# Attention in a fused block: probabilities times values in 32-column blocks, normalised in token order

## What was changed

- The values' blocks have 32 columns a head instead of 128: two heads of a pair have their 8 values and one column of ones in adjoining places. A product writes 32 partitions of the accumulator instead of 128; the four pairs of a half take partitions 0, 32, 64 and 96, and both heads of a unit lie in different column groups of the array, with the order of keys and heads interleaved (`weigh`).
- `weigh` runs later: units 0 and 1 in unit 4, 2 and 3 in unit 5, 4 in unit 6, 5 in unit 7, and the last two in the next step as before. The ring of probabilities has 8 places instead of 4.
- Normalisation: ScalarE copies the bank, four transposes bring tokens to partitions, VectorE takes one reciprocal of 32 sums per partition and one multiplication, two transposes bring features back, and ScalarE copies them out. The four reciprocals of 64x128 and their multiplications are gone, as is the early half in the last step.
- The expert stage's tiles no longer share the values' memory. Two warming products before the last `finish` are gone.

```diff
-RING = 4
+RING = 8
+TILE = 32
+WEIGH = {4: (0, 1), 5: (2, 3), 6: (4,), 7: (5,)}
-        vst = sb("vst", [P, 2, TT, H, P])
+        vst = sb("vst", [P, 2, TT, H, TILE])
-        rec = sb("rec", [P // 2, 2 * T])
+        rec = sb("rec", [P, 2 * H])
+        nat = sb("nat", [P, T])
+        def head_of(slot):
+            return 8 * (slot // 8) + 2 * (slot % 4) + slot // 4 % 2
+        def pairs_of(a, first, apart, n):
+            return bass.AP(a.tensor, a.offset + first, [list(a.ap[0]), [2 * TILE, TT * H // 2], [apart, 2], [1, n]])
-        late, used = vst[:].rearrange("p a t h c -> p (a t h c)"), 0
+        late, used = sb("late", [P, RING3 * (ROW + 2 * D) + 2 * HK * P]), 0
...
+        def out_of_bank(act, b):
+            act.wait_ge(av_pe, UNITS * (b + 1))
+            wait(act, turned_pe, b)
+            act.activation(avs[:], AV, ACT.Copy).then_inc(av_sb, 1)
+        def attended(act, b):
+            act.wait_ge(back_pe, b + 1)
+            wait(act, fin_pe, b)
+            act.activation(attnT[:], AV[:, 0:T], ACT.Copy).then_inc(attn_ok, 1)
...
                     if u == 1 and has(i - 1) and has(i):
-                        b = i - 1
-                        act.wait_ge(av_pe, UNITS * (b + 1))
-                        wait(act, attn_ok, 4 * b)
-                        act.activation(avs[:], AV, ACT.Copy).then_inc(av_sb, 1)
+                        out_of_bank(act, i - 1)
                     if falls(i, u, B, 1):
-                        act.wait_ge(av_pe, UNITS * B)
-                        act.activation(avs[:, T:2 * T], weighted(B - 1)[:, 1], ACT.Copy).then_inc(av_sb, 1)
+                        out_of_bank(act, i - 1)
+                        attended(act, i - 1)
...
+                    if u == 3 and has(i - 1) and has(i):
+                        attended(act, i - 1)
...
         def weigh(pe, b, par, u):
             n = UNITS * b + u
             pe.wait_ge(mask_ok, 2 * n + 2)
             if u == 0:
-                wait(pe, av_sb, b)
+                wait(pe, attn_ok, b)
                 pe.wait_ge(v_sb, b + 1)
-            for j in range(2):
-                h = 2 * u + j
-                out = weighted(b)[:, h // 8]
-                pe.matmul(out, vst[:, par, 0, h, :], probs[:, u % RING, T * j:T * j + T], start=(h % 8 == 0),
-                          stop=False, skip_group_check=True)
-                ins = pe.matmul(out[:, P:T], vst[:, par, 1, h, :], probs[:, u % RING, 2 * T + P * j:2 * T + P * j + P],
-                                start=False, stop=(h % 8 == 7), skip_group_check=True)
+            first = T * (u // 4)
+            for key, (at, n, from_) in enumerate(((0, T, 0), (P, P, 2 * T))):
+                for j in range(2):
+                    slot = 2 * u + j
+                    q = TILE * (slot % 4)
+                    ins = pe.matmul(AV[q:q + TILE, first + at:first + T], vst[:, par, key, head_of(slot), :],
+                                    probs[:, u, from_ + n * j:from_ + n * j + n], start=(slot < 4 and key == 0),
+                                    stop=(slot >= 12 and key == 1), skip_group_check=True)
             ins.then_inc(av_pe, 1)
+        def turn_weighted(pe, b):
+            pe.wait_ge(av_sb, b + 1)
+            for t in range(TT):
+                for r in range(2):
+                    at = P * (2 * t + r)
+                    ins = pe.transpose(AV[:, at:at + P], avs[:, T * r + P * t:T * r + P * t + P], ident[:])
+            ins.then_inc(turned_pe, 1)
+        def turn_back(pe, b):
+            pe.wait_ge(nat_ok, b + 1)
+            for t in range(TT):
+                ins = pe.transpose(AV[:, P * t:P * t + P], nat[:, P * t:P * t + P], ident[:])
+            ins.then_inc(back_pe, 1)
...
-                    if u >= 2 and has(i):
-                        weigh(pe, i, par, u - 2)
+                    if u in WEIGH and has(i):
+                        for unit in WEIGH[u]:
+                            weigh(pe, i, par, unit)
...
                     if u == 1 and has(i - 1) and not has(i):
-                        keep_warm(WARM_FINISH)
+                        turn_weighted(pe, i - 1)
+                        turn_back(pe, i - 1)
                         finish(pe, i - 1)
...
+                    if u == 2 and has(i - 1) and has(i):
+                        turn_weighted(pe, i - 1)
+                    if u == 3 and has(i - 1) and has(i):
+                        turn_back(pe, i - 1)
...
-        def sums_inverse(dve, b, c):
-            dve.wait_ge(av_sb, b + 1 if c < 2 or has(b + 1) else b + 2)
-            dve.reciprocal(rec[:, P * c:P * c + P], avs[P // 2:P, P * c:P * c + P]).then_inc(rec_ok, 1)
-        def normalize(dve, b, c):
-            dve.wait_ge(rec_ok, 4 * b + c + 1)
-            wait(dve, fin_pe, b)
-            n, at = c // 2, P * (c % 2)
-            dve.tensor_tensor(attnT[64 * n:64 * n + 64, at:at + P], avs[0:P // 2, P * c:P * c + P],
-                              rec[:, P * c:P * c + P], ALU.mult).then_inc(attn_ok, 1)
+        def normalize(dve, b):
+            dve.wait_ge(turned_pe, b + 1)
+            wait(dve, nat_ok, b)
+            of = AV.rearrange("p (n c) -> p n c", c=TILE)
+            dve.reciprocal(rec[:].rearrange("p (n g) -> p n g", g=2), of[:, :, 2 * DH:2 * DH + 2]).then_inc(rec_ok, 1)
+            dve.wait_ge(rec_ok, b + 1)
+            dve.tensor_tensor(nat[:].rearrange("p (n g d) -> p n g d", g=2, d=DH),
+                              of[:, :, 0:2 * DH].rearrange("p n (g d) -> p n g d", g=2),
+                              rec[:].rearrange("p (n g d) -> p n g d", g=2, d=1).broadcast_to([P, H, 2, DH]),
+                              ALU.mult).then_inc(nat_ok, 1)
...
                         if has(i - 2):
                             choose(dve, i - 2, 2 * u - 2)
-                        sums_inverse(dve, i - 1, u - 1)
+                        if u == 3:
+                            normalize(dve, i - 1)
                         if has(i - 2) and 2 * u - 1 < CHOICES:
                             choose(dve, i - 2, 2 * u - 1)
-                        normalize(dve, i - 1, u - 1)
```

More of the change, by code:

```diff
@@ L25 @@
 WARM_MAXIMA = 2
-WARM_FINISH = 2
 WARM_EXPERTS = 6
@@ L139, in build @@
         AV = PS[:, 6, :]
-        def blocks(a, first):
-            return bass.AP(a.tensor, a.offset + first, [list(a.ap[0]), [P * H // 2, 2 * TT], [P + DH, H // 2], [1, DH]])
+        def head_of(slot):
+            return 8 * (slot // 8) + 2 * (slot % 4) + slot // 4 % 2
+        def pairs_of(a, first, apart, n):
+            return bass.AP(a.tensor, a.offset + first, [list(a.ap[0]), [2 * TILE, TT * H // 2], [apart, 2], [1, n]])
         MISC = PS[:, 7, :]
@@ L226, in build @@
             "rec_ok", "attn_ok", "fin_pe", "x2_ok", "vst_ok"))
+        turned_pe, nat_ok, back_pe = sem("turned_pe"), sem("nat_ok"), sem("back_pe")
         av_sb, nbias_ok = sem("av_sb"), sem("nbias_ok")
@@ L303, in falls @@
             return isinstance(i, int) and (i, u) == (step, unit)
[L305 to L310, removed]
         def due(i, u, par, unit, last_but_one, last):
@@ L476, in _ @@
                         wait(act, av_pe, n - RING + 1)
-                        act.activation(probs[:, u % RING, :], EX[u % 2][:, 0:CHUNK],
+                        act.activation(probs[:, u, :], EX[u % 2][:, 0:CHUNK],
                                        ACT.Exp, scale=SCALE).then_inc(exp_ok, 1)
@@ L505, in _ @@
                         wait(act, av_pe, UNITS * (b - 1))
-                        act.activation(blocks(vst[:, 1 - par], 0),
-                                       MISC[:, 0:T].rearrange("p (n h d) -> p n h d", n=2 * TT, h=H // 2),
+                        act.activation(pairs_of(vst[:, 1 - par], 0, TILE + DH, DH),
+                                       MISC[:, 0:T].rearrange("p (n h d) -> p n h d", n=TT * H // 2, h=2),
                                        ACT.Copy).then_inc(v_sb, 1)
@@ L559, in mask @@
         def mask(pool, n, u):
-            p = probs[:, u % RING, :]
+            p = probs[:, u, :]
             pool.wait_ge(exp_ok, n + 1)
@@ L585, in _ @@
             for n in range(2):
-                pool.memset(blocks(vst[:, n], P // 2), 1.0).then_inc(vst_ok, 1)
+                pool.memset(pairs_of(vst[:, n], 2 * DH, TILE + 1, 1), 1.0).then_inc(vst_ok, 1)
             for c in range(4):
@@ L712, in scores @@
             for j in range(2):
-                pe.matmul(EX[u % 2][:, T * j:T * j + T], ks[:, par, 2 * u + j, 0:P],
-                          qs[:, par, 2 * u + j, :], start=True, stop=True)
+                h = head_of(2 * u + j)
+                pe.matmul(EX[u % 2][:, T * j:T * j + T], ks[:, par, h, 0:P], qs[:, par, h, :], start=True, stop=True)
             for j in range(2):
-                ins = pe.matmul(EX[u % 2][:, 2 * T + P * j:2 * T + P * j + P], ks[:, par, 2 * u + j, P:T],
-                                qs[:, par, 2 * u + j, P:T], start=True, stop=True)
+                h = head_of(2 * u + j)
```

(4 more changed lines are left out.)

## The computation

```python
def mla_attention(x, Wq, Wdkv, Wuk, Wuv, Wo, ln_g, ln_b):
    b, t, _ = x.shape                                   # t = 256, N_HEADS = 16, HEAD_DIM = 8
    q = (x @ Wq.T).reshape(b, t, N_HEADS, HEAD_DIM).transpose(0, 2, 1, 3)
    latent = layernorm(x @ Wdkv.T, ln_g, ln_b)
    k = (latent @ Wuk.T).reshape(b, t, N_HEADS, HEAD_DIM).transpose(0, 2, 1, 3)
    v = (latent @ Wuv.T).reshape(b, t, N_HEADS, HEAD_DIM).transpose(0, 2, 1, 3)
    q = apply_rope(q)
    k = apply_rope(k)
    scores = jnp.einsum('bhqd,bhkd->bhqk', q, k) / np.sqrt(HEAD_DIM)
    scores = jnp.where(causal, scores, -jnp.inf)
    attn = jax.nn.softmax(scores, axis=-1)
    out = jnp.einsum('bhqk,bhkd->bhqd', attn, v).transpose(0, 2, 1, 3).reshape(b, t, D_MODEL)
    return out @ Wo.T
```

## Baseline

| what | value |
|---|---|
| time, median of 3 | 389.64 us (388.64 to 399.01) |
| span of the profiled execution | 384.0 us |
| PE busy | 314.4 us (82%) |
| weight loads (PEld) busy | 217.8 us (57%) |
| DVE busy | 229.5 us (60%) |
| ACT busy | 121.3 us (32%) |
| POOL busy | 162.0 us (42%) |
| one step, 240.81 to 268.20: PE / DVE / ACT / POOL busy | 25.52 / 20.67 / 11.61 / 12.48 us of 27.39 |
| PEclk in 40 slices of the span | 9999855565599999999999999999989997889999 |

### Its profile

How to read it: one execution, slowest core, us unless ns; L and a number is a source line. 1 busy time by engine, 2 the same in 40 slices (tenths; PEclk the granted TensorE clock), 3 DMA queues, 4 the chain that set the end, 5 groups by cost and what they waited for, 6 DMA issues and landing times. The chain is left out here.

```text
span 384.0 us, 7086 instructions
## 1 busy us (share of the span) xinstructions
PE 314.4 (82%) x1898; PEld 217.8 (57%) x1899; DVE 229.5 (60%) x717; ACT 121.3 (32%) x285; POOL 162.0 (42%) x318
## 2 busy tenths in 40 slices
PE   1878524579999899899899899899899983698884
PEld 0423213333566676676667666677667762398773
DVE  3858022327346585886886776786765687055552
ACT  1012001211434443534525524535315331043330
POOL 9598012000322333435436425436316365136664
PEclk9999855565599999999999999999989997889999
DMA  8800671110300401302302202302300001523310
GB/s 280 321 1 1 21 39 38 27 27 2 54 2 9 49 0 21 37 3 51 36 0 58 28 0 49 34 0 53 30 2 28 2 29 41 125 70 80 95 55 20
DMA packets 18585, 17.43 MB, mean 45 GB/s; under 512 B 2168, under 2 KB 16504, under 8 KB 18432
## 3 DMA queue, kind: packets, MB, share of 16 engines
q1 hardware_dynamic: 15136, 9.01, 14.7%
q10 hardware_dynamic: 2048, 4.96, 5.2%
q0 software_dynamic: 1376, 3.16, 2.6%
HBM read 8.25 MB, written 4.27 MB: 33 GB/s over the span
## 5 line engine op out<-in xcount | busy, mean ns | idle before, releaser
L566 POOL TENSOR_SCALAR_AFFINE_SELECT probs<-probs 128x256 f32<-128x256 f32 x128 | 51.4, 425 | 122.6 <-ACT probs L477 122.4
L730 PE MATMUL PS<-probs,vst 128*128 128x256 f32 x256 | 82.6, 405 | 1.9 <-POOL probs L566 1.6
L477 ACT ACTIVATE probs<-PS 128x768 f32<-128x768 f32 x64 | 51.8, 811 | 96.8 <-PE PS L716 96.7
L1094 DVE TENSOR_REDUCE mx<-PS 128x2 f32<-128x512 f32 x64 | 42.7, 686 | 28.3 <-PE PS L751 27.6
L732 PEld LDWEIGHTS PS<-probs,vst 128*128 128x128 f32 x256 | 50.3, 196 | 7.3
L732 PE MATMUL PS<-probs,vst 128*128 128x128 f32 x256 | 50.7, 281 | 0.0
L730 PEld LDWEIGHTS PS<-probs,vst 128*128 128x128 f32 x256 | 39.6, 195 | 6.3 <-POOL probs L566 1.8
L1097 DVE TENSOR_REDUCE mx<-PS 128x4 f32<-128x512 f32 x32 | 22.0, 689 | 24.6 <-PE PS L758 24.5
L749 PE MATMUL PS<-ks,qs 32*128 32x256 f16 x128 | 26.6, 290 | 12.2 <-DMA ks<-parts 12.2
L1017 PE MATMUL PS<-second,vst 128*128 x152 | 32.1, 299 | 0.7 <-ACT vst L542 0.7
L1079 DVE RECIPROCAL rec<-avs 64x128 f32<-64x128 f32 x32 | 30.1, 945 | 3.9 <-ACT avs L494 3.0
(11 more groups left out here) (191 smaller groups left out, 559.3 us busy)
## 6 DMA issues: line engine op xcount, KB each, us to landing
vst<-sorted_rows SPq DMA_DIRECT2D x19, 128.5 KB, 2.1
qs<-parts SPq DMA_DIRECT2D x32, 64.0 KB
ks<-parts SPq DMA_DIRECT2D x32, 64.0 KB
w<-pack ACTq DMA_DIRECT2D x1, 1040.5 KB, 9.9
X<-x SPq DMA_DIRECT2D x4, 256.0 KB, 8.7
second<-pack ACTq DMA_DIRECT2D x4, 256.0 KB, 10.5
w<-pack ACTq DMA_DIRECT2D x1, 674.0 KB, 7.5
sorted_rows<-blank SPq DMA_DIRECT2D x5, 128.5 KB, 4.4
```

The costliest lines, as they stand in the source:

```text
L477: act.activation(probs[:, u % RING, :], EX[u % 2][:, 0:CHUNK], ACT.Exp, scale=SCALE).then_inc(exp_ok, 1)
L566: pool.affine_select(out=blocks, in_=blocks, compare_op=ALU.is_ge, fill=0.0, base=0, pattern=[[0, 2], [1, P]], channel_multiplier=-1).then ...
L730: pe.matmul(out, vst[:, par, 0, h, :], probs[:, u % RING, T * j:T * j + T], start=(h % 8 == 0), stop=False, skip_group_check=True)
L1094: dve.tensor_reduce(mx[:, par, 1, 4 * g + 2 * r:4 * g + 2 * r + 2], bank.rearrange("p (h k) -> p h k", h=2), AX_X, ALU.max).then_inc(max_o ...
```

## Timing with the edit

Run time went up by 8.3%.

The changed kernel took 419.9 us (419.25 to 420.82, 4 runs) against 389.14 us before (386.41 to 399.01, 4 runs): ratio 1.083, 95% interval 1.077 to 1.090, so 8% slower. Beside the experiments the kernel before ran seven more times and took 382.79 to 401.7 us (median 390.3); all ratios here compare only the runs within 1.5% of a kernel's fastest, so they can differ a little from the ratio of two medians.

A forecast was written before the change was run, and what follows sets the result against it. It took TensorE as nearly saturated in steady steps except for one hole. Seven steps (about 6 us), the last step (3 us) and shorter clearing (1 us) gave about 10 us, from 389.6 to 380 us, range 366 to 399.

The forecast's parts named there:

- the wait merely grows: Stretch waiting for K's copies: units saved there gain nothing; TensorE's 1.87 us wait grows by 2.6 to about 4.5 us.
- the way to slower: Granted clock falls in the 4.5 us hole: 17 us lost, about 397 us; slower by over 2% had chance 0.22.
- Halving a unit: Probabilities times values on TensorE: column groups overlap, a unit falls from 1.31 to 0.66 us; all eight, 5.2 us a step.
- The six transposes: New normalisation on TensorE: six transposes add 0.8 us a step, scaled from two taking 0.27 us.
- The round trip: First unit's wait for ScalarE, VectorE and ScalarE in the new normalisation: loses an estimated 1 us of 1.8 us a step.
- Seven steps: Steps of the pipeline: net gain of 1.8 us less 1 us each, about 6 us over seven.
- The last step: Final step, without maxima or hole: eight units save 5.2 us, less transposes and a longer serial ending, net 3 us.
- The shorter clearing of the value blocks: GpSimd's 6.93 us clearing ahead of VectorE's normalisation: 5.2 us shorter, 1 us counted since other loads also gate it.

## Afterwards

### Why the prediction was wrong

It forecast 380 us within 366 to 399; the changed kernel took 419.9 us.

**Main cause.** Once a step TensorE waits until the DMA queues have copied the next sequence's K, which its row maxima need. In four of the six full steps that wait is now 4.7 to 5.3 us instead of 1.2 to 1.9 us, and the granted clock falls from full to 0.5, its 1.2 GHz level, in that hole. It then stays there for some 11 us of work. In the two others the clock is at 0.5 nearly throughout, and full only for some 3 us around a wait. Three runs show it. With five throwaway products in the hole and nothing else altered the changed kernel took 376.0 us instead of 419.9 us. With the same products in a busy part of the step it took 442.4 us. And the kernel before, with the products of the three units around the hole left out but for one of 16 columns each, took 404.8 us against a median of 390.3 us beside it, although it did less; the ratio is 1.049, with an interval of 1.030 to 1.068.

**The failed step: "the wait merely grows".** The prediction saw rightly that three of the eight units (a unit is the product of two heads' probabilities and values) lie in a stretch whose length the copies set, so that a saving there only lengthens the wait. It put the new wait at 4.5 us; the traces have 4.7 to 5.25 us. It took the stretch as starting at K's last subtraction. In the traces that stretch grew from 7.7 to 8.4 us, while the time from the issue of Q's copies, just ahead of K's in the same queue, stayed at 10.7 us. But the step that failed is that this idle time went into the sum as free. The clock stood only as the way to slower, with 5 us of work at half clock a step, 2.5 us lost a step and 397 us in the end. The size was wrong as well as the weight. TensorE was busy 10.57 us of the 11.5 us that it spent at half clock behind a hole. From the first maximum of one step to that of the next, a step with the hole takes 31.1 to 31.4 us, and two steps almost wholly at half clock take 37.4 and 37.1 us. With the hole filled, steps at full clock take 26.5 to 27.2 us, 26.9 us in the mean. So a recovered step lost about 4.4 us and a step at half clock about 10.3 us, not 2.5 us.

The prediction read the clock of 0.5 in the profile before as that of idle early slices. Two of those slices, the tenth and the eleventh, have TensorE busy for nine tenths and more, and from 94 to 106 us it was busy 11.87 us of 12 at half clock. That a fall outlasts the idling stood in the trace before.

**Halving a unit: right in kind, too small in size.** Two heads' products written to different column groups, 32 columns of the array each, were assumed to overlap, so that a unit falls from 1.31 to 0.66 us. A unit alone took 0.78 us. Two units that run together fill four column groups and take 0.80 us, so 0.40 us each. The six units outside the hole cost 0.80 + 0.80 + 0.78 + 0.78 = 3.16 us a step instead of the 3.96 us assumed. With the hole filled and both heads in the same group a unit took 1.42 us and the kernel 405.5 us instead of 376.0 us, so the overlap is the whole gain. The Trainium skill, "TensorE: Matmul & The Clock Gate", Part 3 on packing small matmuls, gives 2.38x for three column tiles; this trace has 1.31/0.78 = 1.7x for two groups and 2.62/0.80 = 3.3x for four, in float32.

**The six transposes** that the new normalisation needs were put at 0.8 us. In the run with the hole filled, at full clock, they stand at

```profile
248.56 0.60 PE L751 MATMUL PS<-ident,avs 128*128 128x128 f32 x4
249.09 0.39 PE L721 MATMUL PS<-qs,ks 33*128 33x256 f16 x2
...
251.37 0.39 PE L758 MATMUL PS<-ident,nat 128*128 128x128 f32 x2
251.69 0.39 PE L721 MATMUL PS<-qs,ks 33*128 33x256 f16 x2
```

from 248.56 to 249.09 and from 251.37 to 251.69: 0.85 us. That term held.

**The round trip: 1 us a step forecast.** The first unit was to wait for the sums' way through ScalarE, VectorE and back. In the run with the hole filled TensorE did not wait for it in any of the six full steps. What came instead is a wait of 0.4 us a step for a copy of the latent by ScalarE, and the longer stretch of the copies.

**Seven steps: 6 us forecast, 0.8 us each.** With the hole filled, a step at full clock took 26.9 us from first maximum to first maximum instead of 28.0 us, so 1.1 us less. All six full steps took 167.2 us instead of 169.2 us before. That includes one fall of the clock that hit two steps, of 30.7 and 28.6 us from one projection of the values to the next; the others took 26.1 to 27.6 us. In the changed kernel the same six took 198.4 us.

**The last step: 3 us forecast.** With the hole filled, the rest of the pipeline took 47.8 us instead of 52.9 us, so 5.1 us less; at the changed kernel's low clock it took 57.6 us.

**The shorter clearing of the value blocks: 1 us forecast.** It is shorter, 1.81 us on GpSimd instead of 6.93 us, but the last normalisation of the prologue starts at 20.52 us instead of 20.85 us, since it waits for the inputs' loads:

```profile
17.90 0.87 DVE L1184 BATCH_NORM_STATS2 bst<-X 128x6 f32<-128x128 f32 x4 [2.26 <-DMA X<-x]
20.52 1.71 DVE L1058 TENSOR_SCALAR XN<-X,mv,rstd 128x128 f32<-128x128 f32 x4 [0.48 <-POOL rstd L600]
```

So it gave 0.3 us there, and at the first full step nothing of it is left (102.03 us changed, 101.97 us before).

Taken together, gains of about the size that was summed to 10 us are there once the clock is held: the profiled execution with the filler spans 375.9 us and the one before 384.0 us, 8.1 us apart. That this comes near the forecast is in part luck, as terms missed both ways (the last step gave 5.1 us and not 3 us, the clearing 0.3 us and not 1 us, one fall of the clock took back some 5 us, and the execution before has a short fall of its own). What decided the sign was the clock that the smaller load on TensorE gave away.

### What to carry to other kernels

When a change takes work off TensorE, ask of each piece whether it stands beside a wait that something else sets. There its removal gains nothing and widens an idle hole, and the hole can cost the clock of the work behind it: read the granted clock in a window just behind each wait, and price a fall with the stretch to its return, not with the idle time. Small products of adjoining heads, written to different column groups, overlap well even in float32, and more so when four groups stand in a row; here the hole had to be filled for the change to pay. Moving units into the hole, so that useful work fills it, was not tried.

### What the runs showed of the hardware that was not expected

- The way back to full clock is long and not sure. In the changed kernel it came 11 us of nearly full work after the hole, in the kernel before with the hole made in it after 7 us. From 228 to 299 us it came once, for some 3 us around a wait of 2.1 us (0.92 from 262 to 264 us and 0.93 from 264 to 266), and fell again, and TensorE was busy 33.0 of 33.0 us at 0.5 from 266 to 299. Why it returned in one case and not in the other is open; no run was made for it.
- A fall can come without a long hole. In the kernel before one came behind a wait of 1.87 us (0.52 from 219 to 221 us), while waits of the same length elsewhere had none behind them; that step took 29.8 us from one projection of the values to the next, the others 27.5 to 28.2 us. With the hole filled, the clock fell once where TensorE had been busy 4.60 of 5 us and then without a pause (windows of that run):

```profile
170.00:175.00 5.00, 4.60 (x49) 2.29 (x48) 3.33 (x11) 1.98 (x5) 1.83 (x5) 1.00 0.00 0
175.00:180.00 5.00, 5.00 (x28) 2.48 (x27) 3.04 (x5) 1.78 (x6) 3.68 (x6) 0.70 0.29 87
180.00:185.00 5.00, 5.00 (x27) 2.05 (x26) 3.87 (x23) 2.45 (x5) 3.66 (x10) 0.50 0.45 64
185.00:190.00 5.00, 5.00 (x16) 2.87 (x13) 1.02 (x5) 2.62 (x5) 1.49 (x4) 0.50 0.14 18
190.00:195.00 5.00, 5.00 (x20) 2.06 (x19) 1.10 (x2) 0.00 (x0) 0.00 (x0) 0.93 0.00 0
```

  The cause of these is open as well. The second cost some 5 us. Its 14 us at half clock took some 0.02 off that execution's mean clock of 0.863 (an estimate from the span of 375.9 us).
- Products of 32 columns in one and the same group are slower than the 128-column ones they replace: 1.42 us for a unit alone against 1.31 us. Two such units in a row, in two groups, took 2.28 us against 2.62 us.
